# Routing weights spread over the partitions by loads from memory in place of selector matmuls, with the bias trips on ScalarE's queue

## The chip, the cores and the metric

The kernel runs on one core of a Trainium2 chip, in one launch. The metric is the time on the device in microseconds. Engines: TensorE (PE, with its weight loads PEld), VectorE (DVE), ScalarE (ACT), GpSimd (POOL), and SyncE (SP), which here issues DMAs only.

## What is computed

For each of 16 batch entries of 512 tokens by 128 channels, in float32, four layers follow each other, each added onto its input, which it reads layer-normalised:

```
x = x + attn_a(layernorm(x))   # 16 heads of 64, keys at most 127 back, relative bias
x = x + ffn(layernorm(x))      # mixture of 16 experts, below
x = x + attn_b(layernorm(x))   # 16 heads of 8, attention over heads within a token, rope
x = x + ffn(layernorm(x))      # the same mixture again

# ffn, with rw = gating(h): a softmax over the experts whose logit is above zero,
# [tokens, 16]
q = einsum('btc,ech,bte->bth', h, q_proj, rw)      # k and v likewise
scores = einsum('bqh,bkh->bqk', q, k) / sqrt(128)  # causal
ao  = einsum('bqk,bkh->bqh', softmax(scores), v)
out = einsum('bth,ehc,bte->btc', ao, o_proj, rw)
```

In attn_a the logits get `einsum('bhtn,ntp->bhtp', R, D)`, where D holds a table `b_nd` skewed by the distance of query and key.

## The kernel before

**Stages and bodies.** A batch entry passes through the stages Q (projections of attn_a), A (its attention), R (routing of the first ffn), F1 (first ffn), B (attn_b) and F2 (second ffn, with its routing). One body of the program works on several entries at once, each at another stage: bodies 0 to 3 fill the pipeline, a hardware loop of 12 iterations (i = 4 to 15) follows, and a tail finishes the last entries with the stages E1 to E3 (on F1's memory, the F lane), R2, G1 to G3 (on a second memory, the G lane) and B1 to B3. Every stage is a list of steps such as `("F1", "mm", "qkv", e)`. `parts` gives for each step its pieces by engine with a planned length, `needs` what it waits for. The order in which each engine takes the pieces is written out by hand-coded strings, `ORDER[body][engine]`: a letter is a lane of steps, a number repeats it, and `in_order` decodes them. Engines work strictly in that order and wait on semaphores.

**Expert products.** For expert e the transposed input xT (128 channels by 512 tokens) is multiplied by that expert's weight for each token, which must stand on all 128 partitions. The routing gives rw with tokens on the partitions; `weigh` splits it into three bfloat16 parts (second half of `weigh`, L1501 to L1507, and L1513), step `gt` transposes them with PE into `rwT` (48 rows by 512), and step `bc` (L1864) spreads row e by a matmul with a column of `select`, broadcast over 128 columns, into PSUM bank X3. DVE multiplies the bank by `f_xT` into one of four slots `xs[e % 4]` (L1630), ACT rounds that to float16 (`xparts[.., 0]`, L1314), POOL subtracts for the low part (L1145), and step `mm` adds nine matmuls (three products for each of q, k and v) into banks X0 to X2. `bc` of expert e comes after `mm` of e - 4 in PE's order; DVE waits until POOL is done with the slot. The first four experts of F1, E1 and G1 are made by R or R2 at the end of the body before.

**Output steps.** The slots `xs` also hold the 16 output products `ob` of an ffn: PE fills one of the banks X1, X2, X3, X0 in turn, DVE (ACT for most of the tail) multiplies by the weights, POOL adds (L1160) and folds (L1170, L1176). The next ffn's first experts wait for the last of these in their slot (`slot_last`). Routing of the next ffn is spread among the output steps (`ROUTE_AT`).

**Bias of attn_a.** For each tile t and half h of the heads, ACT copies two banks into G (step `g`, L1275), SP writes G with a skewed pattern into `bias_scratch` (L1059), waits for the landing, and loads it as E (L1065) once ACT's exponentials have finished with the half's former contents. DVE adds E to the scores (step `s`, L1587). SP does nothing else within a body but the load of the next x into `res_a` (L1051).

**Seam.** At the end of a body `hand_on` copies the residuals on (`res_z`, `res_y`, `res_x`, `res_r`; L1523 to L1539), the first after the output DMA of F2 has landed.

## Time and profile before

| | us |
|---|---|
| median of three runs | 3757.9 |
| lowest, highest | 3750.99, 3767.24 |
| profiled run | 3752.07 |
| its span, first to last instruction | 3750.3 |

A row of grouped instructions names line, engine, operation, the tile written and the tiles read, the shapes, a count, then busy time and mean length, and the idle time of the engine just before with what ended it. A selector matmul is at L1868, a product of experts or outputs at L1743 (the helper `three`). PE's length of one matmul in a row contains the overlap with its neighbour, so starts are compared instead.

### The profile page before, as it was taken

To read this page: it belongs to the slowest core of one execution; us is meant where nothing else is said; L and a number is where in the kernel's file an instruction comes from. 1 tells how busy PE (TensorE), PEld (TensorE's weight loads), DVE (VectorE), ACT (ScalarE), POOL (GpSimd) and SP (SyncE) were. 2 spreads that over 40 slices of the span, in tenths; PEclk is the share of its full clock that TensorE was granted. 3 is DMA by queue.
4 is the path that set the end of the run, shared out by engine and by line. 5 is a ranking of instruction groups with operands and counts; after the bars stand their busy time and mean duration, and the time that the engine had idled before them with its cause. 6 is when DMAs were issued, how large, how long until landed. Compare 5 with 4: busy or idle time off the path is not lost.

```text
span 3750.3 us, 69069 instructions
## 1 busy us (share of the span) xinstructions
PE 3456.2 (92%) x19335; PEld 2014.7 (54%) x19335; DVE 2395.0 (64%) x6663; ACT 2040.5 (54%) x5273; POOL 2007.9 (54%) x1884
## 2 busy tenths in 40 slices
PE   5799999999999999999999999999999999988687
PEld 2675665565645556464555646556564555633233
DVE  2533566766747666675766757576674757688874
ACT  4576565646545465554546555454654546434445
POOL 1001454755647465565746647475564746556565
PEclk8889999999999999999999999999999999999899
DMA  5232132212112021221212112121211212100000
GB/s 166 78 128 88 60 102 65 69 41 85 52 41 85 30 87 50 70 68 41 69 41 85 52 59 84 41 69 41 85 52 44 82 31 96 38 1 1 1 4 9
DMA packets 183266, 223.90 MB, mean 60 GB/s; under 512 B 14873, under 2 KB 163738, under 8 KB 166170
## 3 DMA queue, kind: packets, MB, share of 16 engines
q1 hardware_dynamic: 166002, 214.16, 17.9%
q10 hardware_dynamic: 16808, 4.52, 0.5%
q8 instruction: 182, 2.98, 0.4%
q14 instruction: 274, 2.24, 0.2%
HBM read 145.26 MB, written 73.40 MB: 58 GB/s over the span
## 4 chain that ended last, share of the span: by engine, by line
PE 69%; DVE 13%; issue 6%; POOL 6%; ACT 2%; DMA 2%; DVEq 0%; POOLq 0%; ACTq 0%; SPq 0%
PE bank_X L1743 25%; PE bank_OV L1832 7%; PE bank_S L1743 5%; PE bank_S L1811 5%; PE bank_TP L1821 4%; PE bank_X L1868 4%; PE bank_TP L1849 4%; PE bank_TP L1743 2%; POOL xs L1160 2%; DVE gt L1453 2%; PE bank_X L1907 2%; PE bank_OV L1743 2%; PE bank_X L1893 2%; DVE L L1587 1%; PE bank_S L1788 1%
## 5 line engine op out<-in xcount | busy, mean ns | idle before, releaser
L1743 PE MATMUL bank_X<-FPT,wf 128*128 128x512 f16 x4176 | 1032.6, 387 | 25.6 <-issue 20.9
L1145 POOL TENSOR_TENSOR FPT<-xs,FPT 128x512 f16<-128x512 f32 x464 | 550.1, 1190 | 549.7 <-ACT FPT L1205 548.6
L1743 PEld LDWEIGHTS bank_X<-FPT,wf 128*128 128x128 f16 x4176 | 386.8, 100 | 499.1 <-issue 119.2
L1296 ACT ACTIVATE L<-L,nmx 128x256 f32<-128x256 f32 (+1 forms) x1024 | 479.6, 472 | 199.8 <-DVE nmx L1587 199.7
L1630 DVE TENSOR_TENSOR xs<-bank_X,f_xT 128x512 f32<-128x512 f32 x464 | 320.2, 690 | 381.5 <-PE bank_X L1868 362.5
L1160 POOL TENSOR_TENSOR xs<-xs 128x512 f32<-128x512 f32 x324 | 414.6, 1280 | 273.5 <-DVE xs L1641 247.0
L1205 ACT ACTIVATE FPT<-xs 128x512 f16<-128x512 f32 x464 | 287.6, 626 | 462.5 <-DVE xs L1630 462.4
L1832 PEld LDWEIGHTS bank_OV<-V,PT 128*128 128x128 f32 x3584 | 456.1, 193 | 76.3 <-ACT PT L1205 26.9
L1832 PE MATMUL bank_OV<-V,PT 128*128 128x64 f32 x3584 | 478.5, 275 | 17.4 <-ACT PT L1205 8.1
L1205 ACT ACTIVATE PT<-bank_TP 128x512 f32<-128x512 f32 (+1 forms) x512 | 275.4, 538 | 330.3 <-PE bank_TP L1821 328.5
L1587 DVE CUSTOM_DVE_ANT_0 L<-bank_S,E 128x256 f32<-128x256 f32 (+1 forms) x1024 | 345.8, 387 | 170.2 <-PE bank_S L1811 121.4
L1021 POOL TENSOR_TENSOR W<-att,qkvb 128x1024 f32<-128x1024 f32 x116 | 339.1, 2936 | 151.0 <-ACT att L1359 151.0
L1743 PE MATMUL bank_X<-wf,qv 128*128 128x512 f16 x1392 | 363.0, 381 | 1.5 <-DVE lg L1616 1.0
L1641 DVE TENSOR_TENSOR xs<-bank_X,rw 128x512 f32<-128x512 f32 x416 | 277.4, 684 | 72.5 <-PE bank_X L1743 52.3
L1821 PE MATMUL bank_TP<-ident,L 128*128 128x128 f32 x1792 | 291.0, 279 | 8.9 <-ACT PT L1205 3.0
L1811 PE MATMUL bank_S<-KT,QT 64*128 64x256 f32 (+1 forms) x2048 | 269.8, 380 | 12.4 <-DVE nmx L1587 6.2
L1821 PEld LDWEIGHTS bank_TP<-ident,L 128*128 128x128 f32 x1792 | 212.9, 146 | 81.7 <-issue 30.2
L1205 ACT ACTIVATE G<-bank_S 128x512 f32<-128x512 f32 x256 | 151.6, 594 | 149.6 <-PE bank_S L1788 135.2
L1868 PE MATMUL bank_X<-rwT,select 48*128 48x512 bf16 x464 | 181.3, 391 | 50.0 <-DVE xs L1630 49.6
L1811 PEld LDWEIGHTS bank_S<-KT,QT 64*128 64x128 f32 x2048 | 172.0, 190 | 82.7 <-issue 47.7
L1296 ACT ACTIVATION_READ_ACCUMULATOR L<-L,nmx 128x1 f32 x1024 | 194.3, 190 | 0.0
L1743 PEld LDWEIGHTS bank_X<-wf,qv 128*128 128x128 f16 x1392 | 133.6, 102 | 109.5 <-issue 14.3
(308 smaller groups left out, 5467.4 us busy)
## 6 DMA issues: line engine op xcount, KB each, us to landing
E<-bias_scratch SPq DMA_DIRECT2D x128, 1024.0 KB, 4.8
bias_scratch<-G SPq DMA_DIRECT2D x128, 512.0 KB, 4.5
res_a<-in_L_attn_a_X SPq DMA_DIRECT2D x16, 256.0 KB, 2.9
out<-res_z ACTq DMA_DIRECT2D x13, 256.0 KB, 2.6
bias_scratch<-E SPq DMA_DIRECT2D x2, 1024.0 KB, 6.5
V<-in_L_attn_a_Wq SPq DMA_DIRECT2D x1, 512.0 KB, 4.9
V<-in_L_attn_a_Wk SPq DMA_DIRECT2D x1, 512.0 KB, 6.2
V<-in_L_attn_a_Wv SPq DMA_DIRECT2D x1, 512.0 KB, 7.4
```

The costliest lines, as they stand in the source:

```text
L1021: return engine.tensor_tensor(out=W[:, half * 1024:half * 1024 + 1024].rearrange("p (h d g) -> p h d g", d=DB, g=HB), in0=att[:, half * 12 ...
L1145: v.tensor_tensor(out=xparts[:, e % 4, 1], in0=xs[:, e % 4], in1=xparts[:, e % 4, 0], op=ALU.subtract).then_inc(lo_pool[g].sem, 1)
L1160: v.tensor_tensor(out=to, in0=to, in1=xs[:, part_of(t, q)], op=ALU.add).then_inc(out_adds[g]["pool"].sem, 1)
L1205: return v.activation(dst, src, ACT.Copy, scale=scale)
L1296: i = v.activation(L[:, u % LOGITS, h, lo:], L[:, u % LOGITS, h, lo:], ACT.Exp, bias=nmx[:, u % LOGITS, h:h + 1], scale=-1.0, accum_out=su ...
L1587: i = v.tensor_tensor_reduce(out=L[:, u % LOGITS, h, lo:], in0=bank[n][:, h * 2 * P + lo:(h + 1) * 2 * P], in1=E[:, p // 4, head % 8, lo:] ...
L1630: v.tensor_tensor(out=xs[:, e % 4], in0=filled_bank(bank_of(s))[:, :], in1=f_xT[:, :], op=ALU.mult).then_inc(free[bank_of(s)].sem, 1)
L1743: last = mm(to, w(i), xv(j), start=start and n == 0, stop=stop and n == 2)
L1811: i = mm(into[:, h * 2 * P + lo:(h + 1) * 2 * P], QT[part, head // 2, cols(t)], KT[part, head // 2, max(t - 1, 0) * P:(t + 1) * P], start= ...
L1821: i = trp(to[:, cols(n)], L[:, u % LOGITS, h, cols(c)], ident[:, :])
L1832: i = mm(bank["OV"][:, head % 8 * DQ:(head % 8 + 1) * DQ], PT[:, u % 2, h * len(keys) + n, :], V[:, kt, head * DQ:(head + 1) * DQ], start= ...
L1868: mm(clear(bank_of(s))[:, :], select[:, s[3]:s[3] + 1].to_broadcast([3 * NE, P]), rwT[:, :], start=True, stop=True).then_inc(full[bank_of( ...
```

## The change

The weights are transposed once in float32 (`rwT`, 16 rows by 512, scaled by ACT), SP writes them into a scratch `routing` in memory and then loads, for each expert, its row into all 128 partitions of the expert's slot `xs[e % 4]`. DVE multiplies the slot in place. The selector matmuls, their bank use and the three-part split are gone. In the F lane xT stays in PSUM bank X3 and DVE reads it there; the output steps rotate over three banks. In the G lane DVE reads xT from SBUF. SP now follows DVE's order of `bc` steps. ACT waits itself for the products of e - 4 (`mm_done`) before it rounds. The bias write and load and the load of x become ScalarE steps `kw`, `ke` and `xl` with places in its order. All `ORDER` strings are new; planned lengths change (`pp` 2.1 to 1.2, `gl` 1.0 to 0.5), and so do due times between steps (loads 3.3, bias write 4.3, bias load 5.0 us).

In the loop's new string for ACT, which has 213 steps, the steps between the bias write and the bias load of the same half are, from tile 0 half 0 to tile 3 half 1: 31, 7, 11, 9, 17, 16, 18 and 8. In DVE's string the end of a body reads: last output product, R's product 0, division of the last attention tile, R's products 1 and 2, addition of B, addition of A's last projection, R's product 3.

```diff
-OUT_BANKS = ["X1", "X2", "X3", "X0"]
+OUT_BANKS = ["X1", "X2", "X0"]
...
+def bias_of(t, h):
+    return [("A", "kw", t, h), ("A", "ke", t, h)]
...
+            if p % 4 == 3:
+                s += bias_of(t + 1, p // 4)
...
-        return [OUT_BANKS[(s[2] * (NE // EG) + s[3]) % 4]]
-    return {"tr": ["X2"], "gl": ["X1"], "gt": ["X2"], "bc": ["X3"], "qkve": ["X0", "X1", "X2"], "vt": ["X3"],
+        return [OUT_BANKS[(s[2] * (NE // EG) + s[3]) % 3]]
+    return {"tr": ["X2" if stage in SECOND else "X3"], "gl": ["X1"], "gt": ["X2"], "qkve": ["X0", "X1", "X2"], "vt": ["X3"],
...
+        return [(("A", "ss", s[2] // 2), 0), (("A", "ke", t, p // 4), 5.0)]
+    elif k == "kw":
+        t, h = s[2:]
+        return [(g_step(t, 2 * h + 1), 0)] + [(("A", "ke", t - 1, h), 5.0)] * (t > 0)
+    elif k == "ke":
+        t, h = s[2:]
+        return [(("A", "kw", t, h), 4.3)] + [(("A", "s", (t - 1) * HP + 4 * h + 3), 0)] * (t > 0)
...
+        routing = nc.dram_tensor("routing", (2, NE, TOK), f32, kind="Internal")
...
             def body(batch):
-                a = batch.get("A")
-                if a is None:
-                    return
-                if not starting(batch):
-                    wait_apart(sp, handed_r.sem, handed_r.before(a, "x"))
-                    sp.dma_start(res_a[:, :, :], xv[a]).then_inc(x_in.sem, 16)
-                for n, (t, g) in enumerate(halves):
-                    made_by = g_step(t, 2 * g + 1)
-                    sig = free[bank_of(made_by)]
-                    wait_apart(sp, sig.sem, sig.at(batch["body"], made_by))
-
-                    wait_apart(sp, bias_in.sem, bias_in.at(a if t else a - 1, ((t - 1) % NT, g)))
-                    skew = bass.AP(tensor=scratch, offset=g * P * row + 1, ap=[[row + 1, P], [2 * P, HP], [1, WIN]])
-                    sp.dma_start(skew, G[:, :, :]).then_inc(bias_out.sem, 16)
-                    wait_apart(sp, bias_out.sem, bias_out.at(a, (t, g)))
-
-                    wait_apart(sp, probs.sem, probs.at(a if t else a - 1, (t - 1) % NT * HP + 4 * g + 3))
-                    if starting(batch) and n == 1:
-                        wait_apart(sp, w_done["dve"], w_count("dve", "wc"))
-                    sp.dma_start(E[:, g], scratch.ap()[g]).then_inc(bias_in.sem, 16)
+                i_body = batch["body"]
+                for s, b, part in work("dve", batch):
+                    if s[1] != "bc":
+                        continue
+                    stage, _, phase, e = s
+                    lane = GROUP[stage]
+                    m, f = memory[stage], {"R": "F1", "R2": "G1"}.get(stage, stage)
+                    before = next((x for x in befores(stage) if batch[x] is not None), None)
+                    rows = routing.ap()["FG".index(lane)]
+                    if e == 0:
+                        gt_done = free[bank_of((stage, "gt"))]
+                        wait_apart(sp, gt_done.sem, gt_done.at(i_body, (stage, "gt")))
+                        if before:
+                            wait_apart(sp, x_made[lane].sem, x_made[lane].at(i_body, (before, "bc", phase, NE - 1)))
+                        sp.dma_start(rows, m.rwT[:, :]).then_inc(weights_out[lane].sem, 16)
+                        wait_apart(sp, weights_out[lane].sem, weights_out[lane].at(i_body, (stage, "gt")))
+                    if e >= 4:
+                        wait_apart(sp, *lo_made(f, i_body, phase, e - 4))
+                    elif before:
+                        out_slot(sp, before, batch[before], *slot_last(e))
+                    sp.dma_start(m.xs[:, e % 4], rows[e:e + 1, :].to_broadcast([P, TOK])).then_inc(slot_in[lane][e % 4].sem, 16)
...
-                    if k == "tr" and g == "Q":
+                    if k == "xl":
+                        if not starting(batch):
+                            act.wait_ge(handed_r.sem, handed_r.before(b, "x"))
+                            act.dma_start(res_a[:, :, :], xv[b]).then_inc(x_in.sem, 16)
+                    elif k == "kw":
+                        t, h = s[2:]
+                        made_by = g_step(t, 2 * h + 1)
+                        sig = free[bank_of(made_by)]
+                        act.wait_ge(sig.sem, sig.at(i_body, made_by))
+                        act.wait_ge(bias_in.sem, bias_in.at(b if t else b - 1, ((t - 1) % NT, h)))
+                        if starting(batch) and t + h == 0:
+                            act.wait_ge(filled, 16 * 2)
+                        skew = bass.AP(tensor=scratch, offset=h * P * row + 1, ap=[[row + 1, P], [2 * P, HP], [1, WIN]])
+                        act.dma_start(skew, G[:, :, :]).then_inc(bias_out.sem, 16)
+                    elif k == "ke":
+                        t, h = s[2:]
+                        act.wait_ge(bias_out.sem, bias_out.at(b, (t, h)))
+                        act.wait_ge(probs.sem, probs.at(b if t else b - 1, (t - 1) % NT * HP + 4 * h + 3))
+                        if starting(batch) and (t, h) == (0, 1):
+                            act.wait_ge(w_done["dve"], w_count("dve", "wc"))
+                        act.dma_start(E[:, h], scratch.ap()[h]).then_inc(bias_in.sem, 16)
...
-                        copy(dst, src[0:3 * NE] if k == "gt" else src).then_inc(free[n].sem, 1)
+                        copy(dst, src[0:NE] if k == "gt" else src, SPLIT / UNSPLIT if k == "gt" else 1.0).then_inc(free[n].sem, 1)
...
-                        made_xs = free[bank_of(s)]
-                        act.wait_ge(made_xs.sem, made_xs.at(i_body, s))
-                        copy(xparts[:, e % 4, 0], xs[:, e % 4]).then_inc(x_hi[g].sem, 1)
+                        lane = GROUP[s[0]]
+                        act.wait_ge(x_made[lane].sem, x_made[lane].at(i_body, s))
+                        if e >= 4:
+                            product = ({"R": "F1", "R2": "G1"}.get(s[0], s[0]), "mm", phase, e - 4)
+                            act.wait_ge(mm_done[lane].sem, mm_done[lane].at(i_body, product))
+                        copy(xparts[:, e % 4, 0], xs[:, e % 4]).then_inc(x_hi[lane].sem, 1)
...
-                if half == 1:
-                    then(tt(A(5), to, gb[:, 0], ALU.subtract))
-                    then(v.tensor_copy(gb[:, 1], A(5)))
-                    v.tensor_copy(rwsp[:, :, 0:NE], gb[:, 0])
-                    v.tensor_copy(rwsp[:, :, NE:2 * NE], gb[:, 1])
-                    tt(rwsp[:, :, 2 * NE:3 * NE], A(5), gb[:, 1], ALU.subtract).then_inc(routed[f].sem, 1)
-                    return
                 dve.wait_ge(gate_exp[f].sem, gate_exp[f].at(b, "x"))
                 then(tt(A(3), A(11), A(9), ALU.mult))
                 then(red(S(7), A(3), ALU.add))
                 then(v.reciprocal(S(8), S(7)))
-                then(v.scalar_tensor_tensor(to, A(3), UNSPLIT, wide(S(8)), ALU.mult, ALU.mult))
-                then(v.tensor_copy(gb[:, 0], to))
...
-                        before = next((x for x in befores(s[0]) if batch[x] is not None), None)
-                        if e >= 4:
-                            dve.wait_ge(*lo_made({"R": "F1", "R2": "G1"}.get(s[0], s[0]), b, phase, e - 4))
-                        elif before:
-                            out_slot(dve, before, batch[before], *slot_last(e))
-                        v.tensor_tensor(out=xs[:, e % 4], in0=filled_bank(bank_of(s))[:, :], in1=f_xT[:, :],
-                                        op=ALU.mult).then_inc(free[bank_of(s)].sem, 1)
+                        lane = GROUP[s[0]]
+                        landed_in = slot_in[lane][e % 4]
+                        dve.wait_ge(landed_in.sem, landed_in.at(i_body, s))
+                        v.tensor_tensor(out=xs[:, e % 4], in0=xs[:, e % 4],
+                                        in1=f_xT[:, :] if lane == "G" else bank["X3"][:, :],
+                                        op=ALU.mult).then_inc(x_made[lane].sem, 1)
...
-                            i = trp(to[0:3 * NE, cols(t)], rwsp[:, t], ident[:, :])
+                            i = trp(to[0:NE, cols(t)], m.rw[:, weights_at[s[0]], t], ident[:, :])
                         i.then_inc(full[bank_of(s)].sem, 1)
-                    elif k == "bc":
-
-                        if s[2:] == ("qkv", 0):
-                            ready(s[0], "gt")
-                        mm(clear(bank_of(s))[:, :], select[:, s[3]:s[3] + 1].to_broadcast([3 * NE, P]), rwT[:, :],
-                           start=True, stop=True).then_inc(full[bank_of(s)].sem, 1)
...
+                        if part == 2 and e < NE - 4:
+                            i.then_inc(mm_done[GROUP[s[0]]].sem, 1)
```

## Rows read from the trace of the kernel before

**Rows 1.** The page: busy time and share of the span, instructions; chain that ended last.

```profile
PE 3456.2 (92%) x19335; PEld 2014.7 (54%) x19335; DVE 2395.0 (64%) x6663; ACT 2040.5 (54%) x5273; POOL 2007.9 (54%) x1884
...
PE 69%; DVE 13%; issue 6%; POOL 6%; ACT 2%; DMA 2%; DVEq 0%; POOLq 0%; ACTq 0%; SPq 0%
```

**Rows 2.** Windows, all engines: stretch, length, busy time (count) by engine, clock, DMA, GB/s.

```profile
606.50:3271.00 2664.50, 2548.65 (x14489) 1495.03 (x14487) 1759.24 (x4990) 1452.84 (x3684) 1569.31 (x1440) 0.99 0.19 61
3271.00:3750.00 479.00, 389.05 (x1605) 167.50 (x1604) 345.70 (x675) 220.53 (x616) 289.63 (x275) 0.91 0.01 3
```

**Rows 3.** Windows of L1868 alone: stretch, length, PE busy, PEld busy, clock, DMA, GB/s.

```profile
160.00:606.50 446.50, 14.13 (x36) 3.35 (x36) 0.95 0.28 87
606.50:3271.00 2664.50, 149.06 (x383) 35.52 (x383) 0.99 0.19 61
3271.00:3750.00 479.00, 37.79 (x93) 8.55 (x93) 0.91 0.01 3
```

**Rows 4.** Timeline of PE: start, length, instruction, count [idle before <-releaser], in us.

```profile
1507.29 0.39 PE L1868 MATMUL bank_X<-rwT,select 48*128 48x512 bf16 x1
...
1509.65 0.39 PE L1868 MATMUL bank_X<-rwT,select 48*128 48x512 bf16 x1
...
1514.07 0.82 PE L1743 MATMUL bank_X<-FPT,wf 128*128 128x512 f16 x3
1514.73 0.81 PE L1743 MATMUL bank_S<-a_xT,wr 128*128 128x512 f16 x3
```

**Rows 5.** Timeline of PE at the seam between two iterations.

```profile
1494.78 3.41 PE L1743 MATMUL bank_X<-FPT,wf 128*128 128x512 f16 x15 [2.40 <-issue]
...
1502.58 0.39 PE L1868 MATMUL bank_X<-rwT,select 48*128 48x512 bf16 x1 [2.68 <-DVE xs L1630]
1502.90 4.45 PE L1743 MATMUL bank_X<-FPT,wf 128*128 128x512 f16 x12
```

**Rows 6.** Windows: the stretch after the seam's second wait.

```profile
1502.90:1507.29 4.39, 4.39 (x14) 1.52 (x13) 1.85 (x9) 0.92 (x2) 4.13 (x5) 0.61 0.00 0
```

**Rows 7.** Waits of PE in the loop: total us, times, longest.

```profile
PE bank_X L1868 <- DVE xs L1630: 36.0, 24, 5.3
```

**Rows 8.** Waits of PE in the tail.

```profile
PE bank_OV L1868 <- DVE QT L1630: 13.1, 7, 3.9
...
PE bank_X L1868 <- DVE xs L1630: 9.0, 7, 2.2
```

**Rows 9.** Groups of DVE by form: busy us, mean ns | idle before.

```profile
L1453 DVE TENSOR_TENSOR xs<-xs 128x512 f32<-128x512 f32 x24 | 21.1, 880 | 5.2 <-ACT xs L1205 2.3 <-POOL xs L1160 1.3 <-issue 0.7
...
L1453 DVE TENSOR_TENSOR gt<-rw,gb 128x64 f32<-128x64 f32 x29 | 17.4, 601 | 0.5
```

**Rows 10.** The page, part 6: DMA issues, KB each, median us to landing.

```profile
E<-bias_scratch SPq DMA_DIRECT2D x128, 1024.0 KB, 4.8
bias_scratch<-G SPq DMA_DIRECT2D x128, 512.0 KB, 4.5
res_a<-in_L_attn_a_X SPq DMA_DIRECT2D x16, 256.0 KB, 2.9
```

**Rows 11.** Tile E: landings of its loads.

```profile
DMA to landing us min/median/max: 4.6/4.8/7.7
```

**Rows 12.** The page, part 5: count | busy us, mean ns | idle before.

```profile
L1145 POOL TENSOR_TENSOR FPT<-xs,FPT 128x512 f16<-128x512 f32 x464 | 550.1, 1190 | 549.7 <-ACT FPT L1205 548.6
...
L1630 DVE TENSOR_TENSOR xs<-bank_X,f_xT 128x512 f32<-128x512 f32 x464 | 320.2, 690 | 381.5 <-PE bank_X L1868 362.5
...
L1205 ACT ACTIVATE FPT<-xs 128x512 f16<-128x512 f32 x464 | 287.6, 626 | 462.5 <-DVE xs L1630 462.4
```

**Rows 13.** Windows: the first expert phase of one iteration, and one whole period.

```profile
1494.78:1539.70 44.92, 42.24 (x180) 17.15 (x181) 18.04 (x45) 16.50 (x28) 16.61 (x17) 0.96 0.13 37
1426.65:1648.73 222.08, 211.78 (x1210) 124.05 (x1209) 146.24 (x416) 121.13 (x307) 130.80 (x122) 0.99 0.19 61
```

**Rows 14.** Timeline of SP: length of one issue.

```profile
1431.06 0.36 SPq L1059 DMA_DIRECT2D bias_scratch<-G  x1
```

281 lines of the change are left out of this document (147 added, 134 removed).

## The prediction

> **What bounds the kernel now.** I read the page first: PE is busy 92% of the span, and the chain that ended last lies on PE for 69% [rows 1]. The reader should see one loaded engine. Then the stretches: 12 iterations of the loop take 2664.5 of the 3750.3 us, 222.0 us each, with PE busy 95.7%; the tail of 479 us has PE at 81%, DVE at 72% and POOL at 60% [rows 2]. So in the loop PE's own time sets the period; in the tail the chain runs from engine to engine and PE sets only a part of it. The same stretches for the selector matmuls alone say what the change can take from PE: 149.1 us in the loop, 14.1 before it, 37.8 in the tail, 201 in all for 512 of them [rows 3].
>
> Is a selector matmul really worth 0.39 us, when a product of the same 512 columns takes less? Three products follow three others after 0.66 us, 0.22 each; from one selector's start to the next with nine products between are 2.36 us, and 2.36 - 9 x 0.22 = 0.38 [rows 4]. Yes.
>
> The iteration's seam is the other thing to see [rows 5, 6]: PE stands 2.40 us for "issue" at the loop's turn, then 2.68 us at a selector that waits for DVE xs (an earlier product, late because DVE turned later), and the 12 products that follow take 4.39 us instead of 2.64, at a granted clock of 0.61, a mix of the 2.4 and 1.2 GHz levels. In the whole loop selectors waited 36.0 us for DVE [rows 7].
>
> **The change part by part.**
>
> *Selector matmuls, removed.* Loop: 384 x 0.39 = -149 us, all on the path. Their waits of 36.0 us lose their place, but a product takes it where the weights are late; see below. Before the loop -14. In the tail PE is not the only bound: I take half of 37.8, -19, and of the selectors' 22.1 us of waits for DVE there [rows 8] a quarter, -6.
>
> *The second half of `weigh`, removed.* Six small DVE instructions per router (L1513, L1503 to L1505 and two at L1453); the costliest has a mean of 0.60 us [rows 9], so at most 3.6 us a router. DVE has 28% or more to spare in the loop and the tail [rows 2], and the routing of the next FFN runs beside the output steps of this one: 0 on the path.
>
> *One load per expert, added.* 512 loads of 256 KB, behind 32 writes of 32 KB and a wait for each. The nearest row is the load of `res_a`, also 256 KB, 2.9 us to landing; the 1 MB load of E takes 4.8, at most 7.7 [rows 10, 11]. A load that reads one row 128 times is not in the trace: bounds 2.9 and 7.7, I take 2.9, the row of the same size. Does it fit? A slot goes load 2.9, DVE 0.69, ACT 0.63, POOL 1.19 [rows 12], then its reload: 5.4 us and some 0.4 of handovers for four slots, 1.45 us an expert. PE needs 9 x 0.22 = 1.98 for an expert and took 2.81 in the first expert phase (44.92 us for 16) [rows 13], which without twelve selectors (4.7) and the two stalls (5.1) would be 35.1, 2.2 each. So the ring runs ahead, and the load is hidden within a phase.
>
> *Where the load is not hidden* is at a phase's start. SP takes its waits in order; the loads of slots 1 to 3 stand behind the last addition of the FFN before. DVE takes R's first product, with its wait for a load, ahead of the division of the last attention tile, on which PE's last transposes and projection wait, and the copies at the seam stand behind all of them. Two phase starts an iteration, 0 to 2.9 us each, 0 to 70 us in the loop. PE has attention matmuls queued at the first of them, and at the seam selectors no longer hold PE; I take 1.5 us an iteration, +18.
>
> *Bias trips on ScalarE's queue.* Per iteration 8 writes and 8 loads, some 0.36 us of issue each [rows 14], and the load of x: 6 us of a ScalarE that is busy 121 of 222 [rows 13]. The waits are the danger: `ke` waits for the landing of `kw`, 4.5 us [rows 10], with copies for PE and exponentials behind it. In the loop's order string the nearest pairs, kw and ke of tile 0 half 1 and of tile 3 half 1, have seven and eight ScalarE steps between them, others nine to 31; 213 steps fill some 210 us, so seven are about 7 us: covered, with 2 to spare. Bounds 0 and 8 x 4.5 = 36 us an iteration; I take 0 in the loop and +4 in the first bodies, which have little else to run. SP had these waits to itself before; that nothing is queued behind them on SP was the gain of the old placing.
>
> *Three output banks, not four*, since X3 keeps the transposed x, which DVE now reads from PSUM in the F lane. DVE empties a bank in 0.69 us and PE fills one in 0.66. Between 0 and one DVE product at each fourth step, 8 x 0.69 = 5.5 us an iteration; I take 0, since attention steps stand between the output steps in PE's order.
>
> *The G lane of the tail* multiplies two SBUF operands, 48 times. Such a product of 128x512 has a mean of 0.88 us beside 0.69 with one operand in PSUM [rows 9, 12]: +0.19 x 48 = +9, taken whole. Its bound from above is one wait for a POOL instruction each time, 48 x 1.19 = 57.
>
> The trace's 0.88 against 0.69 has a rule that speaks against this part: the Trainium skill, page "SBUF — State Buffer", section "SBUF: two separate sides", says that a DVE instruction with two SBUF inputs and a GpSimd instruction take a shared pair of ports as an exclusive lock, the loser blocking for the other's whole instruction. Were every G-lane product to lose, the sum would be 3607, not 3559. By that rule the F lane's reading from PSUM keeps its products as they are.
>
> Sum: loop -149 - 36 + 18 = -167; before it -14 + 4 = -10; tail -19 - 6 + 9 = -16; together -193. The profiled run took 3752.1 us (span 3750.3): 3559. The median of the three runs lies 5.8 higher, within their spread, so **3560**.
>
> **The rivals.**
> 1. *PE keeps its gaps* (most of the gain turns into waits of products on late loads, of attention on ScalarE, or of output steps on three banks). For it: the F lane fills the whole iteration in a fixed order, every engine gets denser, and two loads more lie in its chain. Against: 28% or more of slack on each [rows 2]. With all upper bounds of the starts (+52 more) and the banks (+66), or one of them and 2 to 5 us of ScalarE stalls an iteration, it gives 3630 to 3730.
> 2. *The load is slow and the ring becomes the bound: slower than before.* Place: the wait of DVE's product for its slot, 32 times an iteration. Below 4 x 2.2 - 2.9 = 5.9 us to landing nothing shows. From 4 x 2.81 - 2.9 = 8.3 us the phase is as slow as before, and beyond it each microsecond costs 0.25 us an expert, 8 us an iteration, 96 in the loop; there the total is 3726, that of before less the 26 us gained outside the loop, and 9.5 us to landing gives 3840. For it: all 128 rows read the same 2 KB, and E's load runs at the same time. Against: 8.3 is above the longest landing of 1 MB, 7.7.
> 3. *The change does less than it says*, because PE was not what set the period: removing 0.39 us where another engine is late shifts the wait. Then 3735 to 3770. Against it stand 95.7% and PE gaps of only 116 us in the whole loop [rows 2].
>
> On rival 2 the Trainium skill, page "DMA: Bandwidth & Descriptors", section "Issuing engines are not separate DMA queues", says that transfers issued from several engines interleave on the same 16 engines. By it the bias trips leave SP's queue but not the loads' way, and a load beside E's would approach the 4.8 us of E; the sum stays, as that is under 5.9. No run so far has the two side by side.
>
> **How the numbers follow.** Forecast (3485 to 3620): 0.72. Rival 1 and 3 outside the band of no change: 0.18; inside it 0.04. Rival 2: 0.06. The best case is all of 201, all waits of selectors (36.0 + 22.1) and the slow clock of the seam (12 x 1.75 = 21): 3472, which needs no new wait at all. Range 3485 to 3640: it leaves out the far part of rival 1 and the other two. 0.5%, 19 us, is about what a measurement of this kernel can tell from no change. Faster 0.90, same 0.04, slower 0.06.
>
> **What would show it.** Right: a loop period of 205 to 210 us with PE busy near 200; PE's matmul count lower by 512; loads landing in about 3 us and DVE's waits for them only at phase starts; ScalarE's waits for `bias_scratch` at most some tens of us. Wrong: landings over 6 us; ScalarE idle behind a DMA by over 100 us; PE's list of waits led by products on POOL FPT. An even better result would show a seam at full clock.

## The result, and the profile after

The changed kernel takes 3707.36 us, the median of four runs (3704.66 to 3713.61), beside 3755.65 us for the one before, also four runs. The ratio is 0.986, with a 95% interval of 0.984 to 0.989: faster, clear of the noise, but by 1.1 to 1.6% only, 48 us and not the 193 of the forecast, and above the top of the range, 3640. The profiled run took 3709.3 us with a span of 3707.5.

The page of the changed kernel: busy time, granted clock in 40 slices (tenths), and from part 6 the DMA issues with their size and median time to landing.

```profile
PE 3310.2 (89%) x18823; PEld 2015.6 (54%) x18823; DVE 2391.3 (64%) x6471; ACT 2050.9 (55%) x5273; POOL 2023.4 (55%) x1880
...
PEclk8889998999999999999999999999999999999799
...
E<-bias_scratch ACTq DMA_DIRECT2D x128, 1024.0 KB, 4.9
xs<-routing SPq DMA_DIRECT2D x464, 256.0 KB, 3.4
bias_scratch<-G ACTq DMA_DIRECT2D x128, 512.0 KB, 4.7
```

The 512 selectors are gone from PE's count, 19335 to 18823, and 146 us from its busy time [rows 1]. The span fell by 43. So 103 us that PE no longer works, it now waits.

The windows ahead of the loop, over the loop's 12 iterations, and behind it (stretch, length, then busy time and count of PE, PEld, DVE, ACT, POOL, granted clock, DMA share, GB/s), cut at the first product of the loop and of the tail:

```profile
0.00:626.80 626.80, 528.17 (x3203) 365.74 (x3204) 285.93 (x977) 368.56 (x973) 147.37 (x165) 0.90 0.37 113
626.80:3229.40 2602.60, 2424.57 (x14114) 1485.49 (x14112) 1730.54 (x4847) 1462.55 (x3682) 1581.66 (x1438) 0.98 0.34 101
3229.40:3707.50 478.10, 357.49 (x1510) 164.33 (x1509) 374.82 (x648) 219.78 (x618) 294.36 (x277) 0.91 0.18 54
```

Beside the kernel before [rows 2], the loop is 61.9 us shorter (forecast 167), the part ahead of it 20.3 us longer (forecast 10 shorter), and the tail 1.2 us shorter (forecast 16; VectorE works 29 us more in it). The three misses are 105, 30 and 15 us, together the 150 between 3559 and 3709. In the loop PE's idle time rose from 116 us to 178, though the selectors' 36 us of waits [rows 7] are gone.

PE's busy time has two parts as well. The trace records when the granted clock was 0.50, the level of 1.2 GHz. Summed over these records, PE was busy at that level for 62 us of the loop before and for 119 us after; ahead of the loop for 60 and 98 us, in the tail for 56 and 63. Half of each sum is time that the slow clock added (the table of the experiments bears this out). So the three stretches changed like this, in us:

| stretch | PE's work at full clock | added by the slow clock | PE idle | together |
|---|---|---|---|---|
| ahead of the loop | -9.0 | +18.7 | +10.6 | +20.3 |
| loop | -152.3 | +28.2 | +62.2 | -61.9 |
| tail | -35.1 | +3.5 | +30.4 | -1.2 |

The selectors' work, 14, 149 and 37.8 us by [rows 3], did leave, nearly in full; what the forecast missed are new idle time and more work at the slow clock.

PE's waits over these 12 iterations (total us, times, longest):

```profile
PE bank_X L1784 <- POOL FPT L1169: 39.4, 47, 3.3
PE bank_OV L1875 <- ACT PT L1229: 33.2, 12, 3.1
PE bank_X L1784 <- issue: 19.8, 6, 3.5
PE bank_X L1905 <- DVE rw L1554: 12.2, 12, 1.0
```

and VectorE's, over the same stretch:

```profile
DVE xs L1669 <- DMA xs<-routing: 212.9, 101, 4.1
```

The second of PE's lines is new (6.5 us in the kernel before, in 25 waits of at most 0.3 us): once in each iteration PE waits some 2.8 us for a copy of ScalarE that has nothing to do with experts. Here is that place, the start of F2's expert phase. SyncE issues four loads within 2.4 us; in order, the timelines of ScalarE, VectorE and PE (start, length, instruction, count [idle before <-releaser]):

```profile
1373.88 0.37 ACTq L1292 DMA_DIRECT2D bias_scratch<-G  x1
...
1381.87 0.63 ACT L1229 ACTIVATE FPT<-xs 128x512 f16<-128x512 f32 x1 [7.04 <-DVE xs L1669]
1382.40 0.58 ACT L1229 ACTIVATE PT<-bank_TP 128x512 f32<-128x512 f32 x1
...
1381.15 2.04 DVE L1669 TENSOR_TENSOR xs<-xs,bank_X 128x512 f32<-128x512 f32 x3 [2.87 <-DMA xs<-routing]
...
1383.04 1.10 PE L1875 MATMUL bank_OV<-V,PT 128*128 128x64 f32 x8 [2.74 <-ACT PT L1229]
```

The DMA issues of that moment (window 1374.7 to 1377; size, median us to landing):

```profile
xs<-routing SPq DMA_DIRECT2D x4, 256.0 KB, 6.3
```

The bias write of 512 KB leaves ScalarE's queue at 1373.88 and the four expert loads, the first at 1374.77, take 6.3 us (median), where most take 3.1 to 3.4. VectorE stands for the first of them, ScalarE's rounding of that expert stands behind VectorE, the copy PT behind the rounding, and PE behind the copy. At the seam between two iterations it is similar, without a bias trip: the next load can only leave after the last addition of the output steps, at 1266.90, with the output's 256 KB beside it; it lands at 1270.60, and PE starts the products late and runs the first of them at a granted clock of 0.84:

```profile
1274.56 10.28 PE L1784 MATMUL bank_X<-FPT,wf 128*128 128x512 f16 x39 [3.25 <-issue]
...
1274.50:1285.00 10.50, 10.28 (x39) 4.14 (x39) 6.51 (x18) 2.24 (x5) 3.05 (x4) 0.84 0.37 108
```

That is one wait of 3.25 us in place of two of 2.40 and 2.68 [rows 5], so the seam of this iteration did gain, 1.8 us. The profile names nothing that ends this wait ("issue"); that the late loads have a part in it is shown by the runs with thin loads below, where PE's wait at the seam is 1.7 to 2.1 us, against 2.4 to 3.4 here.

### The profile page after: what moved, and what is told of

The parts are those of the page before. It is cut to its first block and busy times, and to the rows that moved or that the text cites. A ratio compares the mean times of both kernels' runs of the same rounds, so it can differ in the third digit from the quotient of the medians.

```text
span 3707.5 us, 67333 instructions
## 1 busy us (share of the span) xinstructions
PE 3310.2 (89%) x18823; PEld 2015.6 (54%) x18823; DVE 2391.3 (64%) x6471; ACT 2050.9 (55%) x5273; POOL 2023.4 (55%) x1880
## 5 line engine op out<-in xcount | busy, mean ns | idle before, releaser
L1784 PE MATMUL bank_X<-FPT,wf 128*128 128x512 f16 x4176 | 996.2, 388 | 62.4 <-POOL FPT L1169 42.4
L1169 POOL TENSOR_TENSOR FPT<-xs,FPT 128x512 f16<-128x512 f32 x464 | 561.0, 1220 | 585.9 <-ACT FPT L1229 585.4
L1784 PEld LDWEIGHTS bank_X<-FPT,wf 128*128 128x128 f16 x4176 | 407.5, 100 | 555.1 <-issue 99.2
L1875 PEld LDWEIGHTS bank_OV<-V,PT 128*128 128x128 f32 x3584 | 466.7, 198 | 84.5 <-ACT PT L1229 41.6
L1669 DVE TENSOR_TENSOR xs<-xs,bank_X 128x512 f32<-128x512 f32 x464 | 307.4, 680 | 267.6 <-DMA xs<-routing 222.6
L1050 POOL TENSOR_TENSOR W<-att,qkvb 128x1024 f32<-128x1024 f32 x116 | 331.0, 2875 | 118.8 <-ACT att L1408 118.8
L1784 PE MATMUL bank_X<-wf,qv 128*128 128x512 f16 x1392 | 374.6, 395 | 16.8 <-DVE qv L1424 9.6
L1864 PE MATMUL bank_TP<-ident,L 128*128 128x128 f32 x1792 | 300.4, 286 | 23.2 <-ACT PT L1229 13.1
L1014 DVE TENSOR_TENSOR W<-qkr 128x1024 f32<-128x1024 f32 x76 | 123.0, 1619 | 113.5 <-POOL qkr L1148 113.1
```

The source lines that it names most:

```text
L1050: return engine.tensor_tensor(out=W[:, half * 1024:half * 1024 + 1024].rearrange("p (h d g) -> p h d g", d=DB, g=HB), in0=att[:, half * 12 ...
L1169: v.tensor_tensor(out=xparts[:, e % 4, 1], in0=xs[:, e % 4], in1=xparts[:, e % 4, 0], op=ALU.subtract).then_inc(lo_pool[lane].sem, 1)
L1669: v.tensor_tensor(out=xs[:, e % 4], in0=xs[:, e % 4], in1=f_xT[:, :] if lane == "G" else bank["X3"][:, :], op=ALU.mult).then_inc(x_made[la ...
L1784: last = mm(to, w(i), xv(j), start=start and n == 0, stop=stop and n == 2)
L1864: i = trp(to[:, cols(n)], L[:, u % LOGITS, h, cols(c)], ident[:, :])
L1875: i = mm(bank["OV"][:, head % 8 * DQ:(head % 8 + 1) * DQ], PT[:, u % 2, h * len(keys) + n, :], V[:, kt, head * DQ:(head + 1) * DQ], start= ...
```

## The experiments

All times of the loop below are worked out in one way: from the issue of one load of x into `res_a` to the one ten iterations later (844.83 and 3016.50 us in the changed kernel), with PE's busy time in that window; both divided by ten. Idle is the difference. The last column is the part of PE's busy time that fell on records with a granted clock of 0.50.

| kernel | total, us | period | PE busy | PE idle | busy at 1.2 GHz |
|---|---|---|---|---|---|
| before | 3755.7 | 222.6 | 212.8 | 9.8 | 5.1 |
| changed | 3707.4 | 217.2 | 202.0 | 15.2 | 9.7 |
| e1 thin bias trips | 3651.1 | 212.2 | 200.5 | 11.7 | 7.1 |
| e2 thin expert loads | 3618.6 | 209.0 | 199.2 | 9.8 | 4.7 |
| e12 thin loads at phase starts | 3645.8 | 211.6 | 200.0 | 11.6 | 5.5 |
| e3 copy of PT first | 3699.0 | 216.2 | 201.9 | 14.3 | 9.6 |
| e5 one bias write later | 3672.0 | 214.3 | 201.2 | 13.1 | 8.1 |
| e9 that, and a load of E earlier | 3653.8 | 212.7 | 200.7 | 12.0 | 7.3 |
| e6 bias trips on SyncE | 3954.4 | 234.5 | 208.9 | 25.6 | 23.3 |
| e7 F lane from SBUF | 3824.4 | 225.8 | 205.4 | 20.3 | 15.7 |
| e4 before, narrow selectors | 3708.9 | 219.9 | 208.4 | 11.5 | 8.9 |
| e10 ten products | 3751.6 | 221.1 | 207.7 | 13.3 | 9.5 |
| e13 e2 with ten products | 3679.0 | 214.1 | 205.4 | 8.7 | 5.5 |
| e14 e9 with ten products | 3707.0 | 216.8 | 206.1 | 10.7 | 6.3 |

In the changed kernel, e1 to e3, e5 to e7, e9 and e12 PE runs the same instructions in the loop. Its busy time there goes from 199.2 to 208.9 us, but less half of the last column it is 196.9 to 197.6 in all eight, and 210.3 in the kernel before: what distinguishes the eight busy times is the clock.

Two bounds for reading the table. e8 and e11, which leave the loop as it is, have periods of 216.8 and 216.7, so half a microsecond is noise. And the kernel before, run again beside each group of experiments, had medians from 3754 to 3765 us, so a difference of 10 us between two totals says little by itself.

The diffs are shortened: a comment stands for the condition that limits an edit to a part of the program.

**Do the bias trips make the loads late?**

```diff
-act.dma_start(skew, G[:, :, :])
+act.dma_start(skew[:, 0:1], G[:, 0:1, :])                    # in the loop
-act.dma_start(E[:, h], scratch.ap()[h])
+act.dma_start(E[:, h, 0:1], scratch.ap()[h, :, 0:1])         # in the loop
```

> The changed kernel, but in the loop the two bias trips move an eighth of their bytes (one head of eight: 64 KB written, 128 KB loaded, so the bias of seven heads is stale); before and behind the loop they are whole. Order, waits and queues stay. Theory A (the bias trips share the 16 DMA engines with the loads of expert rows and make them late): every row load in the loop lands in 3.0 to 3.5 us, not up to 7.6; TensorE's wait of 2.7 us an iteration behind ScalarE's copy of PT (A/t/11, queued behind the late second expert of F2) goes, and the total falls by 12 x 3.2 = 38 us or a little more, to 3655 to 3675. Rival B (the new orders have tighter handovers and TensorE falls to its slow clock more often, whatever the DMA does): that wait stays over 2 us and the total stays at 3695 to 3710.

Measured: 3651.1 us, ratio to the kernel before 0.973 (0.969 to 0.977); 5.0 us an iteration less, 60 in the loop. The four loads at the start of F2 land in 3.3 to 3.7 us and PE's waits for PT behind them are gone. Theory A holds, and gives more than the 38 us it asked for: PE's idle time falls by 3.5 us an iteration, its busy time by another 1.5, nearly all of it half of the time no longer run at 1.2 GHz (9.7 to 7.1). Rival B falls. That the trips' shorter landings free ScalarE instead is ruled out by the changed kernel's trace, in which ScalarE waits for no landing of a trip in the loop.

**What do the loads cost in all, and where?** Every load thin, then only those of experts 0 to 3.

```diff
-sp.dma_start(m.xs[:, e % 4], rows[e:e + 1, :].to_broadcast([P, TOK]))
+k = 16                                    # in the loop; e12: only where e < 4
+sp.dma_start(m.xs[0:k, e % 4], rows[e:e + 1, :].to_broadcast([k, TOK]))
-v.tensor_tensor(out=xs[:, e % 4], in0=xs[:, e % 4], in1=bank["X3"][:, :], op=ALU.mult)
+v.tensor_tensor(out=xs[:, e % 4], in0=ones[:, 0:1].to_broadcast([P, TOK]), in1=bank["X3"][:, :], op=ALU.mult)
```

> The changed kernel, but in the loop each expert's load fills 16 partitions of 128 (32 KB instead of 256 KB), and VectorE multiplies the transposed x by a constant column instead of by the loaded rows (so the experts of the loop are unweighted); waits and order stay. Theory A (what was mis-sized is the load at the two phase starts, 3.4 us alone and 6.3 us beside a bias trip): loads land in some 2 us, VectorE's 20 us an iteration of waiting for them falls below 10, and the total falls by 12 x 3 to 12 x 6 us, to 3635 to 3675. Rival B (handovers and clock): the total stays at 3695 to 3710 though the loads land early.

> The changed kernel, but in the loop only the loads of experts 0 to 3 of each phase are cut to 32 KB (with the product by a constant column for these); the other 12 are whole. If the loads cost at the phase starts, where the prediction put them: nearly all of the 89 us that cutting all 16 gave, 3625 to 3650. If it is the loads inside the phases (ring of four slots): 3680 or more.

Measured: 3618.6 us for all, below the 3635 expected, and 3645.8 for the starts alone, as expected. The windows of ten iterations of the changed kernel, of all loads thin, and of the starts thin, one fence each:

```profile
844.83:3016.50 2171.67, 2019.83 (x11761) 1236.37 (x11759) 1442.48 (x4040) 1219.88 (x3070) 1320.00 (x1200) 0.98 0.34 101
```

```profile
845.96:2935.63 2089.67, 1992.08 (x11761) 1228.60 (x11760) 1438.30 (x4040) 1220.23 (x3070) 1321.12 (x1200) 0.99 0.23 70
```

```profile
847.67:2963.79 2116.12, 1999.82 (x11761) 1229.58 (x11760) 1441.48 (x4040) 1220.47 (x3070) 1321.06 (x1200) 0.99 0.31 95
```

With thin loads, which land in 1.8 us, the period is 209.0, where my terms for the loop (222.6 less 149 + 36 - 18 over 12) gave 208.7. So in the loop the miss has the size of what a load of 256 KB costs over one of 32 KB: 8.2 us an iteration, 98 in 12 (that 209.0 and 208.7 agree so closely is in part luck, see below). Of it 5.6 stand at the phase starts and 2.6 inside the phases. Thin bias trips give 5.0; the two sets overlap, since a thin load is hardly held up by a trip.

**Is it the order on ScalarE rather than the load?** The copy for which PE waits, moved ahead of the rounding that waits for the load.

```diff
+if body == "loop" and e == "act":
+    t = next(x for x in out[e] if x[0] == ("A", "t", 11))
+    out[e].remove(t)
+    out[e].insert(next(i for i, x in enumerate(out[e]) if x[0] == ("F2", "bc", "qkv", 1)), t)
```

> The changed kernel, but in ScalarE's order of the loop the copy A/t/11, for which TensorE waited 2.7 us an iteration, stands ahead of the split of F2's second expert, behind which it was queued. Result unchanged. Theory A (the late load itself holds TensorE): the 2.7 us turn up one step later, at F2/mm/1, and the total stays at 3700 to 3712. Rival B (ScalarE's order, not the load, costs them): 12 x 2.7 = 33 us less, 3675.

Measured: 3699.0 us, 8 less (1.0 in the period), just below the band of theory A and far from the 3675 of the rival. PE's waits for PT are gone from the top of the list, and those for expert slots rose, over ten iterations, from 33.0 us to 71.6. The changed kernel, then this one:

```profile
PE bank_X L1784 <- POOL FPT L1169: 33.0, 40, 2.6
PE bank_OV L1875 <- ACT PT L1229: 27.7, 10, 3.1
```

```profile
PE bank_X L1788 <- POOL FPT L1173: 71.6, 51, 3.5
```

The wait moved one step on. An order can't hide a load that the next step needs too.

**Can the collision be avoided?** The trips stay whole; only their place on ScalarE changes.

```diff
+if body == "loop" and e == "act":
+    for w, after in (("kw", ("F2", "bc", "qkv", 3)), ("ke", ("A", "t", 12))):      # e5: kw alone
+        w = next(x for x in out[e] if x[0] == ("A", w, 2, 0))
+        out[e].remove(w)
+        out[e].insert(next(i for i, x in enumerate(out[e]) if x[0] == after) + 1, w)
```

> The changed kernel, but in ScalarE's order of the loop the bias write A/kw/2/0, which was issued 0.9 us ahead of the loads of F2's experts 1 to 4, stands behind the split of F2's fourth expert. Result unchanged. Theory A (the write shares the DMA engines with these four loads, which landed in 6.2 to 6.5 us): they land in 3.3 to 3.7 us, VectorE's wait of 2.9 us and TensorE's of 2.7 us an iteration go, and the total falls by 25 to 40 us, to 3667 to 3682. Rival D (the write is then late itself: the copy of A/g/2/2 needs its landing, the load of E stands behind it): the gain turns up as a wait there and the total stays within 10 us of 3707.

> The changed kernel with two steps of ScalarE's order in the loop moved: the write A/kw/2/0 behind the split of F2's fourth expert, as in the run with that move alone, and also the load of E, A/ke/2/0, from behind A/s/14 to behind A/t/12, into 3 us in which no expert load is under way. Result unchanged. Theory A (what shares the DMA engines with an expert load that VectorE is about to need costs its delay): the loads of experts 9 to 12 of F2 land in some 3.5 us instead of 4 to 7, and the total falls by a further 5 to 25 us below the 3672 of that run, to 3647 to 3667. Rival D (the load of E then delays experts 5 to 8, or the later loads were covered by the ring of four slots): 3667 to 3680.

Measured: 3672.0 us (ratio to before 0.977, 0.974 to 0.981) and, with both moves, 3653.8 (0.972, 0.969 to 0.975), inside each expectation. In the run with the first move alone, the four loads at the start of F2 (window 1364 to 1366.5) and what VectorE does with them:

```profile
xs<-routing SPq DMA_DIRECT2D x4, 256.0 KB, 3.5
```

```profile
1367.56 1.92 DVE L1673 TENSOR_TENSOR xs<-xs,bank_X 128x512 f32<-128x512 f32 x3
```

3.5 us in place of 6.3, and no idle time ahead of the products. The write now meets the loads of experts 5 to 8, which land in 4.4 to 6.2 us; VectorE waits 1.8 us an iteration there, where PE has products in hand. With the load of E in the quiet window before expert 9's load, the loads of experts 10 to 12 take 3.2 to 3.8 us (medians) instead of 4.1 to 7.1, another 1.6 us an iteration. This version computes the same result and is 54 us faster than the changed kernel and 102 us faster than the one before, from two moved steps.

**Was ScalarE's queue the right place for the trips?** The order in which SyncE takes them, which the edit also sets, is left out here.

```diff
-act.dma_start(skew, G[:, :, :]).then_inc(bias_out.sem, 16)
+sp.dma_start(skew, G[:, :, :]).then_inc(bias_out.sem, 16)
...
-act.dma_start(E[:, h], scratch.ap()[h]).then_inc(bias_in.sem, 16)
+wait_apart(sp, bias_in.sem, bias_in.before(b, (t, h)))
+sp.dma_start(E[:, h], scratch.ap()[h]).then_inc(bias_in.sem, 16)
```

> The changed kernel with the bias trips back on SyncE's queue, in among the expert loads: each stands behind the loads that the steps ahead of it on ScalarE need, and each load of E also waits for the one before it. Result unchanged. The step of the prediction that priced the move to ScalarE's queue at nothing in the loop: with them on SyncE the trips hold up expert loads queued behind their waits, so the time is that of the changed kernel or longer, 3705 to 3760, and ScalarE's busy time in the loop does not change. Rival E (waits for landings on ScalarE's queue are what made the changed kernel slow): 3660 to 3690 with the trips on SyncE, with fewer TensorE waits for ScalarE's PT.

Measured: 3954.4 us, ratio 1.053 (1.048 to 1.057), far above my band. VectorE's waits for expert loads over the window 700 to 3000, the first line of its list:

```profile
DVE xs L1681 <- DMA xs<-routing: 367.7, 79, 13.1
```

Two trips an iteration stand ahead of an expert load: VectorE waits 12.8 us for expert 10 of F2 and 8.7 for expert 15 of F1. ScalarE's busy time is the same, 122 us an iteration. My order on SyncE is one of several, and another might lose less, so this run alone can't say what the trips cost ScalarE. The trace of the changed kernel can: over the whole program ScalarE waits 10.8 us for landings of bias trips, in six places, all ahead of the loop, and 0 in the loop. So rival E falls: waits on ScalarE's queue are not what makes the changed kernel slow.

**What does a product with two SBUF operands cost?** In the loop, by taking the F lane's x from SBUF; in the tail, by taking one operand from the G lane.

```diff
-in1=f_xT[:, :] if lane == "G" else bank["X3"][:, :]          # e7
+in1=f_xT[:, :]
```

```diff
-v.tensor_tensor(out=xs[:, e % 4], in0=xs[:, e % 4], in1=f_xT[:, :], op=ALU.mult)   # e8, G lane
+v.tensor_scalar(xs[:, e % 4], xs[:, e % 4], 1.0, None, ALU.mult)
```

> The changed kernel, but VectorE's product of the F lane takes the transposed x from its copy in SBUF, as the G lane's does, not from PSUM: 416 more products with two SBUF operands. Result unchanged. By the price in the prediction (0.88 against 0.69 us, hidden behind TensorE except at phase starts) a product has 0.85 to 0.95 us and the total grows by 0 to 15 us, 3705 to 3722. Rival F (a product with two SBUF operands waits out whole instructions of GpSimd, as the mean of 1.06 us in the tail hints): 1.05 us or more in the loop too, VectorE 10 us busier an iteration, and 3725 to 3780.

> The changed kernel, but in the tail VectorE's product of the G lane is replaced by a multiplication of the loaded rows by the constant 1, one SBUF operand in place of two (the G lane's projections are then not of x). Theory G (the two-operand products, 1.06 us in the mean and up to 3.3 us, lengthen the tail and GpSimd's and VectorE's other work beside them): a mean of 0.7 us or less, VectorE's 375 us of work in the tail fall by 15 to 25, and the total by 8 to 20 us. Rival H (the tail is set by its chain through other steps): the total stays within 5 us of 3707.

Measured: e7 3824.4 us, ratio 1.018 (1.014 to 1.022), 117 us slower than the changed kernel and above even the band of rival F; e8 3690.3, 17 less than the changed kernel, in its band. Of the 17 only a part can be seen in the traces: the profiled run of e8 was its slowest, 3702.2, and its tail is 6.6 us shorter, 471.5 for 478.1. VectorE's product over ten iterations, in the changed kernel and in e7 (count | busy, mean ns | idle before):

```profile
L1669 DVE TENSOR_TENSOR xs<-xs,bank_X 128x512 f32<-128x512 f32 x320 | 212.2, 680 | 219.1 <-DMA xs<-routing 178.5 <-issue 39.6
```

```profile
L1669 DVE TENSOR_TENSOR xs<-xs,f_xT 128x512 f32<-128x512 f32 x320 | 351.2, 1120 | 156.2 <-DMA xs<-routing 116.7 <-issue 38.1
```

The mean grows from 0.68 to 1.12 us, VectorE is 12.9 us busier an iteration and GpSimd 7.4. The tail of the changed kernel shows how. First the G lane's products (minimum, median, maximum ns), then the longest of them, and what GpSimd does at that time:

```profile
L1669 DVE TENSOR_TENSOR QT<-QT,KT x48: 677/693/3310, 3276.7 to 3660.5; 128x512 f32<-128x512 f32 x48
...
3326.41 3.31 DVE L1669 TENSOR_TENSOR QT<-QT,KT 128x512 f32<-128x512 f32 x1
...
3326.37 2.80 POOL L1050 TENSOR_TENSOR W<-att,qkvb 128x1024 f32<-128x1024 f32 x1
3329.14 1.60 POOL L1169 TENSOR_TENSOR QT<-QT 128x512 f16<-128x512 f32 x1
```

The median is that of a product with one SBUF operand, 0.69 us. The longest starts as GpSimd begins 2.80 us of work and ends 0.55 us after GpSimd has done with it; each of the ten longest overlaps work of GpSimd that had begun first. The mean over the 48 is 1.06. In e8 the operation with one SBUF operand has 0.74 in its place, a little above the 0.7 expected, and VectorE's work in the tail falls from 374.8 to 358.4 us.

By the Trainium skill, page "SBUF — State Buffer", section "SBUF: two separate sides", VectorE with two SBUF inputs and GpSimd hold a shared pair of ports exclusively and the loser waits out a whole instruction; these rows agree, and the F lane's reading from PSUM, which seemed a detail of the change, is worth 117 us.

**What is PE's own time worth?** In the kernel before, a selector of 64 columns; in the changed kernel, a tenth product for 30 experts an iteration, 30 x 0.216 = 6.5 us (nine products run in 1.94 us).

```diff
-mm(clear(bank_of(s))[:, :], select[...].to_broadcast([3 * NE, P]), rwT[:, :])
+mm(clear(bank_of(s))[:, 0:64], select[...].to_broadcast([3 * NE, P]), rwT[:, 0:64])      # e4
```

```diff
+if part == 0 and e > 0:                                          # e10, e13, e14, in the loop
+    mm(bank[n][:, :], wf[:, j, 1, e, :], xparts[:, e % 4, 0], start=False, stop=False)
```

> The kernel before, with its own orders, four output banks and selector matmuls, but in the loop a selector writes 64 columns instead of 512, and VectorE reads those 64 eight times over (the weights of the experts are wrong). It takes from TensorE's time in the loop what the change took, and nothing else. Step 1 of the prediction (TensorE's own time is on the path): 0.33 us or so for each of 384 selectors, 127 us less, 3615 to 3640, a loop period of about 211.5 us. Rival C (the period in the loop was not set by TensorE's time, so removing it shifts waits): less than half of that, 3690 or more, with TensorE idle over 15 us an iteration.

> The changed kernel, but in the loop TensorE runs 10 products for each of experts 1 to 15 instead of 9 (one is added twice, so the projections are wrong): 30 x 0.216 = 6.5 us more of TensorE's own time an iteration. If TensorE's time is on the path at its full price, as the prediction took it for the selectors: 12 x 6.5 = 78 us more, 3785. If half of it hides in waits for loads and other engines (rival C): 3735 to 3755. If the rings of loads and splits bind in the expert phases, so that TensorE has slack there: under 3730.

> Both edits in one: in the loop an expert's load is cut to 32 KB (product by a constant column), and TensorE runs a tenth product for experts 1 to 15. The tenth product alone cost the changed kernel 4.3 us an iteration of its 6.5, with TensorE idle 1.9 us less. If that third was hidden in waits for late loads, with the loads early it has nothing to hide in: the period grows by 6 to 6.5 us over that of the thin loads alone (209.0), the total by 70 to 80 us to 3690 to 3700. If it hides elsewhere (in the handovers of attention): again some 4 to 5 us, 3665 to 3680.

> The kernel with both bias trips moved into the quiet of the loads (3654) and the tenth product. By the same reasoning, since it lies between the two: 5 to 6 us an iteration over its 212.7, the total 3715 to 3730. If the price of TensorE's time does not hang on the loads: 4.3 us an iteration, 3705.

The first of these expectations rested on a wrong price. In e4 two selectors with nine products between them start 2.18 us apart, against 2.36 before [rows 4], so 64 columns save 0.18 us and not 0.33: 5.8 us an iteration, not 10.6. The rows of PE:

```profile
1505.52 0.20 PE L1872 MATMUL bank_X<-rwT,select 48*128 48x64 bf16 x1
...
1507.70 0.20 PE L1872 MATMUL bank_X<-rwT,select 48*128 48x64 bf16 x1
```

The windows of ten iterations of the kernel before and of e4:

```profile
827.22:3053.05 2225.83, 2128.12 (x12095) 1247.56 (x12093) 1466.00 (x4160) 1210.75 (x3070) 1307.69 (x1200) 0.99 0.19 61
```

```profile
826.00:3024.96 2198.96, 2084.29 (x12080) 1256.35 (x12080) 1469.52 (x4160) 1212.69 (x3070) 1309.81 (x1200) 0.98 0.19 61
```

The period fell by 2.7 us of these 5.8. The tenth product raised it by 3.9 of 6.5 in the changed kernel, 5.1 with thin loads, 4.1 in e9. So PE's time is on the path at 0.5 to 0.8 of its price, in no run in full. e13 (3679.0) and e14 (3707.0) both came out as I gave them for the reading by which the price does not hang on the loads, though with thin loads it is the nearest to full. (The 4.3 us in the expectations of e13 and e14 were a first reading of e10; by the table it is 3.9.) Of the 6.5 us, 1.1 to 1.9 go into PE's idle time, which shrinks by so much, and PE's busy time grows by 5.4 to 6.2 only, 5.8 to 5.9 once the slow clock is taken out. Where the idle time hid the products, if not behind loads, stays open. e4 can be followed further: without the slow clock PE's work fell by 6.3 us, and 1.9 of them came back because PE ran 8.9 us an iteration at 1.2 GHz and not 5.1, 1.7 as idle time.

**Why is the part ahead of the loop longer?**

```diff
+early = isinstance(i_body, int) and 0 < i_body < FIRST        # e1's and e2's edits hold where this does
```

> The changed kernel, but in the three bodies between the first and the loop the bias trips move an eighth of their bytes and an expert load 32 KB instead of 256 KB (the products there are by a constant column). The 128th attention group of the loop's first iteration (the 513th matmul of queries by keys) came 19 us later than in the kernel before, though 48 selectors ahead of it were gone. If shared DMA engines do that as in the loop: it comes 10 to 25 us earlier and the total is 3682 to 3697. If the new orders of these bodies do it (TensorE waits for ScalarE's and VectorE's softmax steps, and its slow clock after them): no more than 5 us earlier, 3700 to 3712.

Measured: 3697.4 us; the mark comes 4.9 us earlier (687.1 for 692.0) and 14 of the 19 us stay. Even the 4.9 are not clear of noise: in the ten other profiled runs whose program ahead of the loop is that of the changed kernel the mark lies between 688.0 and 699.9, in the kernel before at 672.6. The totals differ by 10 us. So the DMAs are at most the smaller part. PE's waits between 507 and 692 us sum to 16.1 us in the changed kernel, led by ScalarE's PT, against 8.1 in the same work before, and to 15.7 in e11, so thin DMAs did not shorten them. Behind them lies this stretch, whose clock column reads 0.50, 1.2 GHz, for 30.7 us:

```profile
PE bank_TP L1864 <- ACT PT L1229: 5.2, 4, 2.8
PE bank_S L1885 <- DVE nmx L1628: 4.3, 4, 1.8
...
555.60:586.30 30.70, 26.27 (x112) 21.70 (x110) 14.75 (x43) 10.49 (x31) 12.46 (x9) 0.50 0.22 69
```

26 us of work at half the clock is 13 us lost. In the kernel before the clock does not fall between 452 and 824 us. The stretch is not the same in every run: in e11, but also in e1, e3 and e10, which have the same program there as the changed kernel, it lasts 17 us. That the new orders of these bodies cause the waits, and the waits the clock, is what is left, and is argued, not shown; no run tried the old orders with the new loads.

## Why the prediction was wrong, point by point

- *What bounds the kernel.* PE in the loop: right in kind. But removing PE's time pays less than in full (0.5 to 0.8), which 95.7% busy did not show.
- *Selector matmuls, loop -149 and their waits -36.* Without the slow clock PE's work fell by 13.2 us an iteration where 12.4 were forecast; by starts a selector is worth 0.42 us and not 0.39, 13.4 for 32. But 2.3 of it came back at the lower clock, for which the sum had no term, so PE's busy time fell by 10.8. The waits were not gained: with the loads thin, PE idles 9.8 us an iteration, as before. That the sum of the loop's terms and e2 agree to 0.3 us is luck in part: 13.6 us left PE's busy time and not 12.4, and none of the 3.0 of waits was gained where 1.5 net were forecast.
- *One load per expert.* This step failed. I took 2.9 us from `res_a`; alone such a load takes 3.1 to 3.4, beside a bias trip 6.0 to 6.8, beside the load of E up to 7.6. "The load is hidden within a phase" holds in the main only: thin starts give back 5.6 of the 8.2 us, and the 2.6 inside the phases had been put at nothing.
- *Where the load is not hidden.* The place was named rightly, the two phase starts with the division and the last transposes behind them, and mis-sized; with the step before, this is what made the forecast wrong: 1.5 us an iteration against 5.6 at the starts, 8.2 in all, 98 us in the loop for 18. The 67 us at the starts lie just inside the bounds of 0 to 70; the point within them was taken too low. What hangs on a late load is not its wait alone: of the 8.2 us of e2, 5.4 are PE's idle time and 2.5 its work at the lower clock (9.7 us an iteration at 1.2 GHz against 4.7).
- *Bias trips on ScalarE's queue, 0.* ScalarE does not wait for landings in the loop, as predicted, and e6 shows that the one order tried on SyncE is far worse. The price lies elsewhere: the trips moved next to the loads, 5.0 us an iteration. I had put this collision under rival 2 and dismissed it since 4.8 us is below 5.9; that is the test for the ring inside a phase, and at a phase start any lateness counts. Inside the phase the 4.8 was too low as well: the loads of F2's experts 11 and 12 beside E's load took 6.1 and 6.3 us (medians).
- *Three output banks, 0.* No run has four banks with the new loads. The trace speaks for 0: in the loop of the changed kernel no output product waits for VectorE to empty a bank; the only waits of PE on that multiplication are those of the weights' transposes, 0.5 us an iteration, 0.7 before.
- *The G lane, +9.* Mis-sized: the products alone took 1.06 us, +18, and other work of VectorE in the tail 11 us more. e8 gives 17 us back by medians, 6.6 in the tail of its trace. The selectors' -19 and -6 did not come either: PE's work fell by 35 us there, and its idle time rose by 30.
- *Ahead of the loop, -14 + 4.* Failed: +20.3. PE's work fell by 9, and 19 us of slow clock (13 in one stretch) and 11 of idle time came on top; e11 gives the DMAs 5 of it by the mark and 10 by the total, neither well clear of noise.
- *The rivals.* The outcome is rival 1, 3630 to 3730, "most of the gain turns into waits of products on late loads, of attention on ScalarE"; its cause, sharing, I had under rival 2, which did not come. The terms that rival 1 names add up to 3685 at most, so its range was right and its sum too small. I gave rivals 1 and 3 together 0.22 and ended the range inside rival 1.
- *The signs.* Landings of 3.4 us and PE's list of waits led by POOL FPT were both named, one as right, one as wrong; both came. So did landings over 6 us, the sign against the forecast, for some six loads an iteration. The period was to be 205 to 210 us and was 216.9.

By the Trainium skill, page "DMA: Bandwidth & Descriptors", section "Issuing engines are not separate DMA queues", transfers issued from several engines interleave on the same 16 engines; the trace agrees, 3.4 us against 6.3, and I had drawn the wrong conclusion from it.

## What to carry to other kernels

When work moves from an engine to a DMA, price the load twice: within the ring, where only the slots' turn-around matters, and at each point where the ring is empty, where any lateness counts, with every transfer that may be under way at that moment. Moving a large transfer to another queue doesn't take it out of the way; moving it some steps in the order does, and gave 54 us here. And where GpSimd works beside VectorE, look for an operand that can stay in PSUM; here that was worth 117 us in the loop's lane.

## What the runs showed of the hardware that I had not expected

- A load of one 2 KB row into 128 partitions takes 3.1 to 3.4 us alone, 1.8 into 16 partitions. Four of them behind a 512 KB write took 6.3 us each; one of them beside the 1 MB load of E took up to 7.6, and that load 8.0.
- An elementwise product of two SBUF operands has a median of 0.69 us and a mean of 1.12 in e7; the longest takes 3.35 us.
- A selector of 64 columns takes up 0.24 us between products (2.18 less 9 x 0.216), one of 512 takes 0.42.
- Gaps of PE cost twice, in idle time and in work at 1.2 GHz behind them: with the same instructions its busy time is 199.2 us an iteration with 9.8 of idle time, 202.0 with 15.2 and 208.9 with 25.6, at granted clocks of 0.99, 0.98 and 0.94.
